# The skewed position scores with the four heads of a group innermost

**Trace summary.** How to read it: one execution, slowest core, us unless ns; L and a number is a source line. 1 busy time by engine, 2 the same in 40 slices (tenths; PEclk the granted TensorE clock), 3 DMA queues, 4 the chain that set the end, 5 groups by cost and what they waited for, 6 DMA issues and landing times.

```text
span 169.8 us, 3277 instructions; the slowest of 8 cores (163.8 to 169.8 us)
## 1 busy us (share of the span) xinstructions
PE 127.2 (75%) x1196; PEld 85.2 (50%) x1196; DVE 98.6 (58%) x309; ACT 74.2 (44%) x172; POOL 60.1 (35%) x93
## 2 busy tenths in 40 slices
PE   6659799979903829907959989686998699977840
PEld 1547477657603618505648855344335587733420
DVE  0056983787503341503344758895796986479962
ACT  3126667686410625510433462141115478749440
POOL 7006991298700500320000101294811396116401
PEclk9978999999995675985896999996599999999997
DMA  6887000008969995989976000000000000000001
GB/s 105 152 267 236 5 4 4 2 0 129 85 100 208 202 161 114 209 119 162 190 142 173 6 0 0 0 0 4 0 0 0 0 6 0 6 0 0 4 0 31
DMA packets 10306, 12.00 MB, mean 71 GB/s; under 512 B 433, under 2 KB 9522, under 8 KB 10290
## 3 DMA queue, kind: packets, MB, share of 16 engines
q1 hardware_dynamic: 10290, 11.79, 36.8%
HBM read 7.44 MB, written 4.34 MB: 69 GB/s over the span
## 4 chain that ended last, share of the span: by engine, by line
DMA 33%; PE 26%; DVE 26%; issue 5%; ACT 4%; POOL 2%; SPq 1%; POOLq 0%; DVEq 0%; ACTq 0%
DMA scores_x<-padded 24%; PE ps L540 5%; DMA c<-dram_c 5%; DVE max_parts L1265 5%; DMA rel<-scores_x 4%; PE ps L524 4%; PE ps L483 3%; PE ps L512 2%; POOL rstd L351 2%; DVE y L1296 1%; DVE rel L1576 1%; PE ps L494 1%; PE ps L548 1%; DVE padded L1522 1%; ACT padded L1186 1%
## 5 line engine op out<-in xcount | busy, mean ns | idle before, releaser
L983 ACT ACTIVATE probs<-ps 128x512 f32<-128x512 f32 x48 | 26.2, 596 | 11.8 <-PE ps L524 11.7
L1256 DVE CUSTOM_DVE_ANT_0 rel_sum<-rel,ps 128x256 f32<-128x256 f32 x32 | 11.6, 418 | 32.3 <-DMA rel<-scores_x 31.2
L330 POOL TENSOR_SCALAR k_stack<-k_all,columns 128x512 f16<-128x512 f16 x28 | 22.7, 824 | 12.4 <-ACT k_all L954 12.4
L351 POOL TENSOR_TENSOR rstd<-var_eps,mhalf 128x1 f32<-128x1 f32 (+1 forms) x11 | 6.3, 572 | 56.9 <-DVE var_eps L1280 49.7
L579 PE MATMUL ps<-k_all 128*128 128x512 f16 x89 | 24.7, 421 | 1.2 <-DVE k_all L1385 1.2
L483 PE MATMUL ps<-k_stack,q_stack 128*128 128x256 f16 x96 | 16.5, 293 | 11.4 <-DVE neg_max L1256 11.3
L1265 DVE TENSOR_REDUCE max_parts<-ps 128x4 f16<-128x1024 f32 x16 | 19.0, 1224 | 3.6 <-PE ps L483 3.6
L973 ACT ACTIVATE q_max<-ps,columns 128x128 f16<-128x128 f32 x16 | 5.9, 367 | 27.1 <-PE ps L496 27.1
L512 PE MATMUL ps<-columns,rel 128*128 128x128 f32 x64 | 11.9, 348 | 7.3 <-issue 7.3
L524 PE MATMUL ps<-q_max,k_stack 128*128 128x128 f16 x192 | 16.7, 231 | 0.1
L540 PE MATMUL ps<-probs,v_aug 128*32 128x128 f32 x384 | 16.0, 287 | 0.9 <-ACT probs L983 0.9
(11 more groups left out here) (251 smaller groups left out, 238.2 us busy)
## 6 DMA issues: line engine op xcount, KB each, us to landing
scores_x<-padded SPq DMA_DIRECT2D x8, 514.0 KB, 13.0
rel<-scores_x SPq DMA_DIRECT2D x8, 512.0 KB, 8.1
c<-dram_c SPq DMA_DIRECT2D x1, 608.0 KB, 8.8
w_ffn<-dram_w_ffn SPq DMA_DIRECT2D x1, 560.0 KB, 9.8
in_x<-dram_in_x SPq DMA_DIRECT2D x1, 512.0 KB, 10.3
w<-dram_w SPq DMA_DIRECT2D x1, 512.0 KB, 9.6
in_a<-dram_in_a SPq DMA_DIRECT2D x1, 320.0 KB, 3.4
in_y<-dram_in_y SPq DMA_DIRECT2D x1, 256.0 KB, 9.1
```

The costliest lines, as they stand in the source:

```text
L330: pool.tensor_scalar(k_stack[i][:, j, 2 * b:2 * b + 2, :], k_all[:, i % 2, 2 * b:2 * b + 2, :], head_mask[:, j:j + 1], head_ones[:, j:j + ...
L351: pool.tensor_tensor(rstd[:, k, u:u + n], var_eps[:, k, u:u + n], mhalf[:, 0:n], ALU.pow).then_inc(S["rstd"], n)
L983: act.activation(probs[:, u, h:h + 2, :, :].rearrange("p h c t -> p (h c t)"), ps[:, SHIFT_BANK + p, :], ACT.Exp).then_inc(S["exp"], 1)
L1256: dve.tensor_tensor_reduce(rel_sum[:, j % 2, :], rel[:, u, HG * g + j, :], ps[:, j // 2, (j % 2) * T:(j % 2) * T + T], 1.0, -3.0e38, ALU.a ...
```

**Timings so far.**

- median of 3 runs: 178.38 us (175.77 to 179.85)
- span of the profiled execution (slowest core, core 0): 169.8 us
- spans of the eight cores: 163.8 to 169.8 us
- busy share PE / PEld / DVE / ACT / POOL: 75 / 50 / 58 / 44 / 35 %
- chain that ended last, by engine: DMA 33%, PE 26%, DVE 26%, issue 5%, ACT 4%, POOL 2%
- of it the line `scores_x<-padded`: 24%
- mean weight load of a transpose of `rel`: 184 ns
- DMA packets: 10306, of them 433 under 512 B, 9522 under 2 KB, 10290 under 8 KB
- moved: 12.00 MB, mean 71 GB/s
- a store of `padded`: KB, us from issue to landing: 514.0, 13.0
- a load of `rel`: KB, us from issue to landing: 512.0, 8.1

**Computes.**

```python
def rel_shift(x):
    b, h, q, k = x.shape
    x = jnp.pad(x, ((0, 0), (0, 0), (0, 0), (1, 0)))
    return x.reshape(b, h, k + 1, q)[:, :, 1:, :].reshape(b, h, q, k)

scores1 = jnp.einsum('bhqd,bhkd->bhqk', q + r_w_bias[None, :, None, :], k)
rel = (pos_enc[0, :kL] @ Wk + bk).reshape(kL, H, hd).transpose(1, 0, 2)
scores2 = jnp.einsum('bhqd,hkd->bhqk', q + r_r_bias[None, :, None, :], rel)
scores2 = rel_shift(scores2)
# scores = (scores1 + scores2) / sqrt(D), masked; softmax; times v; times Wo
```

**Modification.** The tiles `padded` and `rel` and the tensor `scores_x2` get the head within its group as their innermost dimension. A partition's part of a store is then one run of 257 x 4 floats in both memories (before: four runs of 257 floats), and of a load one run of 256 x 4 floats (before: four of 256). The bytes, the number of transfers and their order stay. The four copies into `padded`, the maxima and the transposes address one head with a stride of four floats.

```diff
@@ -131,12 +131,12 @@
         neg_max, rel_sum = sb("neg_max", [128, SLOTS, HG]), sb("rel_sum", [128, 2, T])
         max_parts = sb("max_parts", [128, SLOTS, HG, BLOCK], F16)
         probs = sb("probs", [128, QT, H, QT, HALF])
-        padded = sb("padded", [128, H, SKEW])
-        rel = sb("rel", [128, QT, H, T])
+        padded = sb("padded", [128, G, SKEW, HG])
+        rel = sb("rel", [128, QT, G, T, HG])
         keep, not_keep, qx_bias = sb("keep", [128, 2]), sb("not_keep", [128, T]), sb("qx_bias", [128, 2])
         qx_scale = sb("qx_scale", [128, 1])
         mask_row, f_parts = sb("mask_row", [1, T], F16), sb("f_parts", [1, 2, T], F16)
-        scores_x2 = nc.dram_tensor("scores_x2", (H, T * SKEW), F32, kind="Internal").ap()
+        scores_x2 = nc.dram_tensor("scores_x2", (G, T * SKEW * HG), F32, kind="Internal").ap()
 
 
         head_out = sb("head_out", [128, QT, G * HALF])
...
@@ -280,8 +280,8 @@
                 sp.wait_ge(S["x2_taken_a"], taken_a[-1] + 2 * (g + 1) if u else taken_a[g])
                 if u == 0:
                     sp.wait_ge(S["x2_taken_d"], taken_d[g])
-                rows = scores_x2[HG * g:HG * g + HG].rearrange("h (q c) -> q h c", c=SKEW)
-                sp.dma_start(rows[HALF * t:HALF * t + HALF], padded[:, HG * g:HG * g + HG, :]
+                rows = scores_x2[g].rearrange("(q c) -> q c", c=SKEW * HG)
+                sp.dma_start(rows[HALF * t:HALF * t + HALF], padded[:, g, :, :].rearrange("p c j -> p (c j)")
                              ).then_inc(S[f"x2_stored{u}{g}"], 16)
 
             def load(u, g):
...
@@ -289,8 +289,8 @@
 
                 for half in range(u + 1):
                     sp.wait_ge(S[f"x2_stored{half}{g}"], 16)
-                rows = scores_x2[HG * g:HG * g + HG, T:T + T * T].rearrange("h (q c) -> q h c", c=T)
-                sp.dma_start(rel[:, u, HG * g:HG * g + HG, :], rows[HALF * t:HALF * t + HALF]
+                rows = scores_x2[g, T * HG:(T + T * T) * HG].rearrange("(q c) -> q c", c=T * HG)
+                sp.dma_start(rel[:, u, g, :, :].rearrange("p t j -> p (t j)"), rows[HALF * t:HALF * t + HALF]
                              ).then_inc(S[f"rel_in{u}{g}"], 16)
 
 
...
@@ -321,7 +321,7 @@
             pool.memset(v_aug[:, 1, :, :, :], 0.0).then_inc(S["v_clear"], 1)
             pool.wait_ge(S["v_clear"], 2)
             pool.memset(v_aug[:, 1, :, :, HD:HD + 1], 1.0).then_inc(S["v_ones"], 1)
-            pool.memset(padded[:, :, 0:1], 0.0).then_inc(S["pad_zero"], 1)
+            pool.memset(padded[:, :, 0, :], 0.0).then_inc(S["pad_zero"], 1)
 
             def key_stack(i, b):
 
...
@@ -509,7 +509,7 @@
                     for j in (2 * p, 2 * p + 1):
                         for c in range(QT):
 
-                            pe.matmul(shifted_place(p, j, c), rel[:, u, HG * g + j, HALF * c:HALF * c + HALF], ident,
+                            pe.matmul(shifted_place(p, j, c), rel[:, u, g, HALF * c:HALF * c + HALF, j], ident,
                                       start=(j == 2 * p and c == 0), stop=False, is_transpose=True)
 
             def shifted(n, s, pairs=(0, 1)):
...
@@ -1004,8 +1004,9 @@
                 act.wait_ge(S["x2"], 2 * (u * G + g) + p + 1)
                 if u:
                     act.wait_ge(S[f"x2_stored0{g}"], 16)
-                bank, head = (2 if u else 2 * (g % 2)) + p, HG * g + 2 * p
-                act.activation(padded[:, head:head + 2, 1:SKEW], ps[:, bank, :].rearrange("p (j c) -> p j c", j=2), ACT.Copy
+                bank = (2 if u else 2 * (g % 2)) + p
+                act.activation(padded[:, g, 1:SKEW, 2 * p:2 * p + 2].rearrange("p c j -> p j c"),
+                               ps[:, bank, :].rearrange("p (j c) -> p j c", j=2), ACT.Copy
                                ).then_inc(S["x2_taken_a"], 1)
 
             def take_values(n, bank):
...
@@ -1253,7 +1254,7 @@
 
                         if s * HG + j >= 2:
                             dve.wait_ge(S["summed"], s * HG + j - 1)
-                        dve.tensor_tensor_reduce(rel_sum[:, j % 2, :], rel[:, u, HG * g + j, :],
+                        dve.tensor_tensor_reduce(rel_sum[:, j % 2, :], rel[:, u, g, :, j],
                                                  ps[:, j // 2, (j % 2) * T:(j % 2) * T + T], 1.0, -3.0e38,
                                                  ALU.add, ALU.max, m[:, j:j + 1]).then_inc(S["summed"], 1)
                     dve.wait_ge(S["summed"], s * HG + HG)
...
@@ -1431,7 +1432,7 @@
 
             def take_positions(g):
                 dve.wait_ge(S["x2"], 2 * g + 2)
-                dve.tensor_copy(padded[:, HG * g + 2:HG * g + HG, 1:SKEW],
+                dve.tensor_copy(padded[:, g, 1:SKEW, 2:HG].rearrange("p c j -> p j c"),
                                 ps[:, 2 * (g % 2) + 1, :].rearrange("p (j c) -> p j c", j=2)
                                 ).then_inc(S["x2_taken_d"], 1)
```

More of the change, by code:

```diff
@@ L163, in decoder @@
                    for lo, n in ((0, IC * D), (IC * D, IC * D), (2 * IC * D, INNER))]
-        stored, later = (carver(m) for m in (padded[:, :, :].rearrange("p h c -> p (h c)"),
+        stored, later = (carver(m) for m in (padded[:, :, :, :].rearrange("p g c j -> p (g c j)"),
                                              probs[:, 1, :, :, :].rearrange("p h c t -> p (h c t)")))
@@ L169, in decoder @@
         W_PLACES = (PLACES[0], (later(IC * D), later(IC * D)), PLACES[0])
-        carve = carver(rel[:, 0, :, :].rearrange("p h t -> p (h t)"))
+        carve = carver(rel[:, 0, :, :, :].rearrange("p g t j -> p (g t j)"))
         x_q, xqT = carve(QT, D), carve(QT, HALF)
@@ L195, in decoder @@
         rs, rs_inv = sb("rs", [128, QT]), sb("rs_inv", [128, QT])
-        carve = carver(padded[:, :, :].rearrange("p h c -> p (h c)"))
+        carve = carver(padded[:, :, :, :].rearrange("p g c j -> p (g c j)"))
         hid, hid_conv, hid_silu = carve(HC, T + 2), carve(HC, T), carve(HC, T)
@@ L200, in decoder @@
         side_taps = carve(2, HALF + 1)
-        carve = carver(rel[:, 1, :, :].rearrange("p h t -> p (h t)"))
+        carve = carver(rel[:, 1, :, :, :].rearrange("p g t j -> p (g t j)"))
         hid_rs, hid_inv, hid_scale = (sb(n, [128, QT]) for n in ("hid_rs", "hid_inv", "hid_scale"))
```

**Forecast.** The prediction took the stage's transfers, above all short-run stores, to bound it, with engines setting the pace afterwards. From 178.4 us it took 12 for the stage and 1 for the TensorE clock: about 165 us, range 157 to 173.

**Effect.** Change in run time: -8.0%.

The changed kernel took 161.83 us (median of 4 runs, 160.08 to 166.14); beside it the kernel before took 177.27 us (median of 4, 175.77 to 179.85). The ratio is 0.920, 95% interval 0.905 to 0.935. (Ratios here leave disturbed runs out, so they differ a little from quotients of medians.) The profiled execution of the changed kernel took 161.97 us, with a span of 160.2 us on its slowest core, core 5. In every run for which both are on record the time is 1.7 to 1.9 us above the longest span. By that, as an estimate, the profile of the kernel before, with its span of 169.8 us, belongs to an execution of about 171.6 us, shorter than any of the four timed ones. So the two profiles lie 9.6 us apart while the medians of the times lie 15.4 us apart.

A forecast was written before the change was run, and what follows sets the result against it.

The forecast's parts named there:

- transfers bound the stage: Position-score stage: it ends on transfers, with stores of `padded` 24% of the chain; a store and a load take 6.8 us.
- the short runs cost work per run: Stage's transfers, above all stores: 1 KB runs cost work each (90 against 269 GB/s); 128 instead of 512 per transfer helps.
- the engines then set the pace, at 4.9 us per slot: Slots after the change: about 4 us of TensorE work plus allowances, seven slots at 4.9 us, no longer paced by transfers.
- 4.3 had been estimated: Period of a store and a load in the stage: from 6.8 to 4.3 us, from 269 GB/s and somewhat slower stores.
- 47 had been put: Start of the first slot's sums: at 47 instead of 53.8 us, as the opening pair is through earlier.
- The last slot was forecast at 81: Last of the stage's slots: at 81 instead of 93.5 us, after seven slots at 4.9 us.
- the 12 us of the sum: Stage of the change: the last slot comes 12 us earlier; outside the stage nothing moves.
- The 1 us more for a steadier clock of TensorE: TensorE: fewer long waits keep up its clock, which saves 1 us more.
- the 13 of the sum: Whole kernel: the predicted saving, 12 us in the stage and 1 us from the TensorE clock.
- The cost of the stride: ACT and DVE writes, DVE and weight-load reads at 16 bytes: 0.7 us per slot allowed, including waits between engines.
- The way to a slower kernel: Stage: stores gain nothing, weight loads and sums double, eight slots grow up to 1 us each: 184 us; slower chance 0.04.

**Why the prediction was right, and where its reason was not.**

The main cause of the outcome: the kernel's stage of skewed position scores was paced by its transfers, and the change made its stores cheap enough to shorten that stage. The stores' own packets took 392 us of DMA engine time per core before and 201 us after; the loads' took 363 and 336 us. The last slot's first sum moved from 93.5 to 83.2 us on the slowest cores, from 91.3 to 80.2 us on the mean of all eight. The time went from 177.3 to 161.8 us, ratio 0.920; 165 us (157 to 173) had been forecast. The direction and the place of the gain were right; why the transfers became cheaper, and what sets the pace afterwards, were not.

- **That transfers bound the stage: right.** The vector engine's wait for loads fell from 31.2 to 10.8 us. With long runs but the old, contiguous operands the kernel took 160.8 us, ratio 0.917, the same as the change within the error: the gain is in the movement of the bytes. (DMA's share of the chain of waits is poor evidence: it fell from 33% to 21% with the change and stayed at 33% in that equally fast kernel.)
- **That the short runs cost work per run: a step that failed.** The prediction compared stores at 90 GB/s with input loads at 269 GB/s and laid the difference on run length. The kernel before, still with 512 runs per transfer, but with stores of 256 floats at multiples of 1024 bytes instead of 257 floats at multiples of 1028 (the last float of each row is left out, and the loads read back without the shift), took 151.6 us, ratio 0.896: at least as much as the change gained, with no longer run anywhere. The changed kernel with its stores evened in the same way, to 4096 bytes, took 151.9 us, ratio 0.894: with even edges a quarter of the runs brings nothing more in time. In the new layout short uneven stores gave 0.951 and short even ones 0.880, on the same chip. Of the 207 us of engine time between these two, 146 us were in the stores' own packets, 36 ns per run, and 60 us in the loads' packets, which kept their size. Nor is it work that every uneven run costs: before the first load was issued, the stores' packets had a mean of 78 against 53 ns but a median of 49 against 47 ns, so a minority of long packets makes the difference. What they wait for is open, and so is whether the start, the length or the pitch of the runs brings it about.
- **How much of the gain this is.** With the changed layout but both transfers cut short again the ratio was 0.957, so the step to 0.920 is somewhat less than half of the gain. It goes with 1024 instead of 4096 uneven runs in the stores. But a long run also lays the four pieces of a partition side by side, and the runs do not separate that from their number.
- **A page's account of such edges.** "DMA: Bandwidth & Descriptors" of the Trainium skill, in "How a descriptor splits into AXI transactions", says that a transfer is cut into transactions of 256 bytes and a leftover, and that one whose start is off a 256-byte boundary begins its first transaction at the boundary below; the page says this of reads. Carried over to the stores, as an estimate, a run of 1028 bytes takes 5 transactions and an even one of 1024 bytes 4, a run of 4112 bytes 17 and one of 4096 bytes 16. The traces agree in direction only: two opening stores took 9.1 us with short uneven runs and 6.0 us with short even ones, 7.8 and 5.3 us with long ones (another chip each). A quarter more for every run is not what the packets show, with medians of 49 and 47 ns.
- **What the prediction did not see: where the runs lie.** In the kernel before, a partition's four runs lay 263,168 bytes apart; the change puts them side by side. With nothing changed but the placement, to 131,584 bytes for the stores and 131,072 for the loads, the kernel before went from 171.4 to 165.0 us (0.963), about as far as the changed layout with short runs (0.957). That is the other half of the gain. Why the distance matters is not settled: it was tried at one distance only, and stores and loads were moved together. The opening stores' packets, 78 ns each where the kernel before had 104 ns on another chip, say that the stores profit.
- **That the engines then set the pace, at 4.9 us per slot: a step that failed, and the near hit is luck.** Seven slots took 33.1 us on the profiled core, 4.7 each, close to the 4.9 counted, but not because of the engines. The changed kernel with even stores, whose engines do the same work on the same strided operands, took 3.5 us per slot on the mean of the eight cores (at a granted clock of 0.96 to 0.99, against 0.91 to 0.96 in the changed kernel); so the engines needed about that at most, and the count was too high by 1.4 us. The changed kernel stayed paced by its transfers, whose period of a store and a load came out at 5.1 us where 4.3 had been estimated (6.8 before). With even stores it was 4.2 us, about the estimate, which had taken the even input loads as its measure. A period too short and engine work too long nearly cancelled.
- **Sizes.** The first slot started at 50.1 us where 47 had been put; part of that is that the self attention of the profiled core ended later (its first store went out at 40.5 against 38.2 us), and copies of 1.12 instead of 0.61 us stand before it. The last slot was forecast at 81 and came at 83.2 us: the 12 us of the sum were 10.3 us in the traces. The 1 us more for a steadier clock of TensorE did not show: the granted clock of the slowest core rose from 0.892 to 0.909, but from the last slot's first sum to the end the slowest core took 76.3 us before and 77.0 us after. The time fell by 15.4 us, more than the 13 of the sum and more than the 9.6 us between the profiled spans. The profiled execution of the kernel before was, by the estimate made with the times, about 6 us shorter than its median run, which makes up that difference; no trace shows where a median run spends these 6 us.
- **The cost of the stride: sized a little low, and without effect.** 0.7 us per slot had been allowed; the sums alone grew from 0.42 to 0.62 us, 0.8 us per slot. But the contiguous layout with the same long runs was no faster (0.917 against 0.920), since the vector engine waited 21.6 us for loads there against 10.8 us. "SBUF — State Buffer" of the Trainium skill, in its note on SBUF cachelines, gives 16-byte lines and a penalty for each access that crosses to a new one; at a stride of four floats every element does, and the copies' step from 0.61 to 1.12 us agrees with that.
- **The way to a slower kernel** needed weight loads and sums to double and stores that gained nothing. The weight loads went from 148 ns (contiguous, with long runs) to 212 ns, the sums from 418 to 617 ns, and a store's landing from 13.0 to 8.7 us. (Eight slots longer by a full 1 us would have made 186 us, not the 184 given.)

**What to carry to other kernels.**

When a store is slow, look at its addresses in device memory as well as its run length: whether runs begin and end on even boundaries, and how far apart the runs of one partition lie. Here a skew by rows of 257 floats made every run of 1028 bytes uneven. It would be worth finding a form of the shift whose stores keep an even pitch; the kernels with even stores (151.6 and 151.9 us) show what it might bring at most, as they leave the shift out.

Here the vector engine's sums became half as long again without a cost in time, as that engine waited for the same transfers; the sum of its busy and idle time, not the duration of an operation, says so.

A number that comes out near the forecast does not confirm the term behind it. The 4.7 us per slot looked like the 4.9 us of engine work that had been counted; the kernel with the same engine work and even stores, at 3.5 us per slot, showed that they were transfer time.

**What the runs showed of the hardware.**

- Stores from SBUF of 512 runs took 352 us of DMA engine time per core in their own packets when a run was 1028 bytes at multiples of 1028, and 206 us when it was 1024 bytes at multiples of 1024: 36 ns less per run over 4096 runs. The loads of 4096 bytes beside them went from 293 to 233 us, where they also lost their shift. In SBUF uneven starts (multiples of 1028 bytes) left the gain of even stores in place: 647 us of engine time in all, as with even starts in SBUF.
- The median packet hardly differed: 49 ns uneven, 47 ns even, among the stores before the first load; the 90th percentile was 155 against 64 ns.
- While only stores ran, runs of 1 KB with even edges moved 204 GB/s at a DMA share of 0.67 and uneven ones 90 GB/s at 1.24 (two kernels, two chips). With stores and loads mixed the even ones moved 357 GB/s at 1.06.
- The kernel took 171.4 us with the uneven runs of a partition 263,168 bytes apart and 165.0 us with 131,584 bytes between them (131,072 for the loads), on one chip.
- Float32 at a stride of 16 bytes in SBUF: a sum over 256 elements went from 418 to 617 ns, a copy of 512 elements from 606 to 1115 ns on ScalarE, and a weight load of 128x128 from 148 to 212 ns (148 with the same long runs and contiguous operands).
